# One block from the experts to the mix, and a second-layer blend split in two

## The diff under test

In the second layer, `kept_part` holds the part of the blend that doesn't depend on the aggregate, g*(b - h) + h, made by ScalarE (`negate`) and VectorE (`keep`), and g is multiplied by the degree factor; the blend is then two operations for each feature block (`mix_last`). The tiles of a part are turned before the last feature block of the next part's aggregate, through four banks. ScalarE does a Sqrt on a constant behind its last relu.

The blocks of the experts, of the tiles and of the mix become one block. The first bank's rows are gathered into `back_first` while the second bank computes. The turn of the gates (`gex`) is put ahead of the last expert product. Four strips of A and four bias products go ahead of the first normalised tile, and stay four tiles ahead; the tile's later steps lag one tile less. Eight buffers, not two, hold the diagonals at the end. Code that only moved into `last_sync`, `last_tensor`, `last_scalar`, `last_vector` and `last_gpsimd` is left out.

```diff
+                def keep(eng, w):
+
+                    at, n = PARTS[w]
+                    cols = slice(at, at + n)
+                    for f0 in range(0, KD, 2):
+                        two = (f0, f0 + 1)
+                        for f in two:
+                            eng.wait_ge(negated, KD * w + f + 1)
+                            eng.wait_ge(gated2, KD * chunks_of[w][-1] + f + 1)
+                            eng.tensor_tensor(kept_part[:, f, cols], kept_part[:, f, cols], G[:, f, cols], ALU.mult).then_inc(blended, 1)
+                        for f in two:
+                            eng.wait_ge(blended, KD * w + f + 1)
+                            eng.tensor_tensor(G[:, f, cols], G[:, f, cols], dis_all[:, cols], ALU.mult).then_inc(scaled, 1)
+                        for f in two:
+                            eng.tensor_tensor(kept_part[:, f, cols], kept_part[:, f, cols], XT[:, f, cols], ALU.add).then_inc(kept, 1)
+
...
+                    def mix_last(w, two):
+
+                        at, n = PARTS[w]
+                        cols = slice(at, at + n)
+                        for f in two:
+                            dve.wait_ge(agg_mm[1], KD * w + f + 1)
+                            after(dve, relu[1], KD * w + f - 1)
+                            dve.wait_ge(scaled, KD * w + f + 1)
+                            dve.tensor_tensor(mix[:, f % 2, 0:n], PS[f][:, 0:n], G[:, f, cols], ALU.mult).then_inc(y_done[1], 1)
+                        for f in two:
+                            dve.wait_ge(y_done[1], KD * w + f + 1)
+                            dve.wait_ge(kept, KD * w + f + 1)
+                            dve.tensor_tensor(mix[:, f % 2, 0:n], mix[:, f % 2, 0:n], kept_part[:, f, cols], ALU.add).then_inc(mixed[1], 1)
...
                             low_of(w - 1)
                     low_of(len(PARTS) - 1)
+                    keep(dve, 0)
+                    keep(dve, 1)
                     for w in range(len(PARTS)):
-                        mix_out(1, w)
+                        mix_last(w, (0, 1))
                         if w:
-                            back(w - 1)
-                    back(len(PARTS) - 1)
+                            back(tiles_of[w - 1][0:2])
+                        mix_last(w, (2, 3))
+                        if w:
+                            back(tiles_of[w - 1][2:4])
+                        if w == 0:
+                            keep(dve, 2)
+                    back(tiles_of[len(PARTS) - 1])
 
                 def layers_scalar(act):
                     act.wait_ge(counted, 1)
...
+                    def negate(w):
+                        at, n = PARTS[w]
+                        act.wait_ge(agg_mm[0], KD * len(PARTS))
+                        for f in range(KD):
+                            col = BIAS_COLS["gnn_b2"] + f
+                            act.activation(kept_part[:, f, at:at + n], XT[:, f, at:at + n], ACT.Identity, bias=bcol[:, col:col + 1],
+                                           scale=-1.0).then_inc(negated, 1)
 
...
+                    negate(0)
                     high_of(len(PARTS) - 1)
                     gates_of(len(PARTS) - 1)
+                    negate(1)
+                    negate(2)
                     for w in range(len(PARTS)):
                         relu_out(1, w)
+                    act.activation(std[:, 0:1], eps[:, :], ACT.Sqrt)
 
...
                     aggregate_part(1, 0)
                     for w in range(1, len(PARTS)):
-                        aggregate_part(1, w)
-                        turn_back(w - 1)
+                        aggregate_part(1, w, lambda f: turn_back(w - 1) if f == KD - 1 else None)
...
+                    pool.wait_ge(first_bank.y_out, 16 * ST)
+                    for t in range(NT):
+                        n = rows(t)
+                        pool.indirect_dma_start(
+                            back_first[0:n, t, :], None, expert_out[0],
+                            bass.IndirectOffsetOnAxis(ap=slot[0:n, 2 * t:2 * t + 1], axis=0)).then_inc(got_first, 16)
+                    pool.wait_ge(second_bank.up_mm, ST)
+                    pool.memset(gated_hot[:, :], 1.0).then_inc(ghot_ones, 1)
+                    pool.wait_ge(second_bank.y_out, 16 * ST)
+                    for t in range(NT):
+                        n = rows(t)
+                        after(pool, tail, 2 * (t - RING) + 1)
+                        pool.indirect_dma_start(
+                            back[0:n, t % RING, :], None, expert_out[1],
+                            bass.IndirectOffsetOnAxis(ap=slot[0:n, 2 * t + 1:2 * t + 2], axis=0)).then_inc(got[t], 16)
+                    last_gpsimd(pool)
 
...
-                    sp.wait_ge(first_bank.y_out, 16 * ST)
+                    sp.wait_ge(second_bank.up_mm, ST)
+                    sp.dma_start(wm[:, :, :], a["wm"].rearrange("(k p) f -> p k f", p=P)).then_inc(w3_in, 16)
+                    sp.dma_start(w1[:, :, :], a["l1_w1"].rearrange("(k p) f -> p k f", p=P)).then_inc(w3_in, 16)
+                    sp.dma_start(w2[:, :], a["l1_w2"]).then_inc(w3_in, 16)
+                    sp.dma_start(rows3[:, :], a["bias_rows"].to_broadcast([P, NROW])).then_inc(w3_in, 16)
                     sp.wait_ge(second_bank.y_out, 16 * ST)
+                    sp.wait_ge(lead, 2 * NT)
+                    last_sync(sp)
...
                     turn_h(second_bank, ST - 1)
+                    pe.wait_ge(graph.added, Q)
+                    for t in range(NT):
+                        m = pe.transpose(HOT_PS[t // 4][0:2 * NE, (t % 4) * P:(t % 4 + 1) * P],
+                                         gex[:, 2 * t:2 * t + 2, :].rearrange("p t e -> p (t e)"), ident[:, :])
+                    m.then_inc(ghot_T, 1)
+                    wide = pe.value_load(flag[0:1, 0:1], min_val=0, max_val=1)
                     down(second_bank, ST - 1, e1)
+                    with pe.If(wide > 0):
+                        general.products(pe)
+
...
+                    pe.wait_ge(a_whole, 1)
+                    pe.wait_ge(bias2_in, 16)
+                    pe.wait_ge(ghot, 3)
+                    for t in range(AHEAD):
+                        strip(t)
+                        bias_product(t)
+                    for t in range(NT + 2):
+                        if t + AHEAD < NT:
+                            strip(t + AHEAD)
+                            bias_product(t + AHEAD)
+                        if t == 1:
+                            pe.wait_ge(w3_in, 64)
+                        if 0 <= t - 2:
+                            second_product(t - 2)
+                        if 0 <= t - 1 < NT:
+                            first_product(t - 1)
+                        if t < NT:
+                            turn_normed(t)
+                        if t == NT:
+
...
+                    pe.wait_ge(rows_saved, 3)
+                    last_tensor(pe)
...
+                    dve.wait_ge(got_first, 16 * NT)
+                    for t in range(AHEAD - 1):
+                        strip_part(t)
+                        lead_bias(t)
+                        lead_output(t)
+                    for t in range(NT):
+                        ahead = t + AHEAD - 1
+                        n = rows(t)
+                        dve.wait_ge(got[t], 16)
+                        dve.wait_ge(lead, 2 * t + 2)
+                        dve.scalar_tensor_tensor(out=X[0:n, t, :], in0=back[0:n, t % RING, :],
+                                                 scalar=gate[0:n, 2 * t + 1:2 * t + 2], in1=X[0:n, t, :],
+                                                 op0=ALU.mult, op1=ALU.add).then_inc(tail, 1)
+                        add_eps(t)
+                        dve.wait_ge(tail, 2 * t + 1)
+                        dve.bn_stats(stats[:, t, :], X[:, t, :]).then_inc(tail, 1)
+                        invert(t)
+                        dve.wait_ge(tail, 2 * t + 2)
+                        dve.bn_aggr(mv[:, t, :], stats[:, t, :]).then_inc(aggr, 1)
+                        if ahead < NT:
+                            strip_part(ahead)
+                            lead_bias(ahead)
+                        norm_root(t)
+                        norm(t)
+                        if ahead < NT:
+                            lead_output(ahead)
+                    dve.wait_ge(inv_step, 2 * NT)
+                    for t in range(NT):
+                        after(dve, rows_mm, t - 7)
+                        dve.tensor_scalar(diag[:, t % 8, :], ident[:, :], inv[:, t:t + 1], None, ALU.mult).then_inc(diags, 1)
+                    dve.wait_ge(rows_saved, 3)
+                    last_vector(dve)
 
...
+                    act.wait_ge(a_whole, 1)
+                    for t in range(AHEAD):
+                        strip_parts(t)
+                        if t < 2:
+                            row_sum(t)
+                    act.activation(marked[:, 1:2], eps[:, :], ACT.Sqrt)
+                    for t in range(NT + 2):
```

(163 more changed lines are left out.)

781 lines of the change are left out of this document (290 added, 491 removed).

## The program it belongs to

```python
x = x + gnn0(layernorm(x))      # two layers: h = relu((1-g)*h + g*(agg(h @ W.T) + b)), g = sigmoid(h @ Wr.T + br)
x = x + experts(layernorm(x))   # a shared FFN and two banks of 8 top-1 routed experts, each times its gate
x = x + gnn1(layernorm(x))      # row_sum[src] over edges; messages A and A^T times x @ Wm, W1, layernorm, W2
x = x + mix(layernorm(x))       # two triangular 512x512 products with a gelu between
return x
```

## Where the time went without the edit

| what | measured |
|---|---|
| median of 3 runs | 812.7 us (812.61 to 819.06) |
| profiled execution, its span | 817.44 us, 815.3 us |
| TensorE busy | 732.1 us (90%) |
| VectorE busy | 508.7 us (62%) |
| ScalarE busy | 227.2 us (28%) |
| strip of A, ten transposes, in the steady tiles | 1.31 us |
| bias product of a tile, in the steady tiles | 1.12 us |
| TensorE waits for VectorE's adds to x in the last part of the first graph step | 7.7 us, 3 times |

### Its profile

How to read it: one execution, slowest core, us unless ns; L and a number is a source line. 1 busy time by engine, 2 the same in 40 slices (tenths; PEclk the granted TensorE clock), 3 DMA queues, 4 the chain that set the end, 5 groups by cost and what they waited for, 6 DMA issues and landing times. The chain is left out here.

```text
span 815.3 us, 13105 instructions
## 1 busy us (share of the span) xinstructions
PE 732.1 (90%) x4069; PEld 533.1 (65%) x4070; DVE 508.7 (62%) x1207; ACT 227.2 (28%) x455; POOL 80.6 (10%) x103
## 2 busy tenths in 40 slices
PE   3989998899999987698899999999996799899798
PEld 2545556685957877455577776677773588777565
DVE  5678887676120357467578777577871675268543
ACT  4411113413122011420023232323322675111441
POOL 8000000000000000517101000000004320000000
PEclk9999999999999998699999999999997799999999
DMA  9920000000030000755558433322225320200002
GB/s 299 405 93 0 1 1 2 0 2 0 1 126 0 1 0 1 226 190 194 185 187 274 150 103 129 123 86 91 77 78 185 107 72 1 104 0 0 25 27 75
DMA packets 39963, 73.81 MB, mean 91 GB/s; under 512 B 3599, under 2 KB 13651, under 8 KB 39658
## 3 DMA queue, kind: packets, MB, share of 16 engines
q1 hardware_dynamic: 35010, 57.18, 20.5%
q0 software_dynamic: 4496, 15.49, 5.5%
q10 hardware_dynamic: 408, 0.50, 0.2%
HBM read 47.65 MB, written 25.51 MB: 90 GB/s over the span
## 5 line engine op out<-in xcount | busy, mean ns | idle before, releaser
L316 PEld LDWEIGHTS PS<-hot_key_a,hot_w_a 128*128 128x128 bf16 x972 | 72.8, 98 | 30.2 <-issue 21.6
L316 PE MATMUL PS<-hot_key_a,hot_w_a 128*128 128x160 bf16 x972 | 87.5, 233 | 5.5 <-DVE hot_w_a L203 2.2
L203 DVE TENSOR_TENSOR hot_w_a<-hot_src_a,part 128x768 bf16<-128x768 bf16 x162 | 85.8, 554 | 8.3 <-DVE hot_key_a L196 5.3
L417 PE MATMUL PS<-XT,w_gate 128*128 128x256 f32 x320 | 86.5, 393 | 0.0
L435 PE MATMUL PS<-w_gnn,XT 128*128 128x512 f32 x160 | 78.6, 617 | 2.3 <-DMA w_gnn<-in_gnn_w 2.3
L1544 PE MATMUL PS<-W,xgT 128*128 x272 | 65.8, 385 | 2.0 <-ACT xgT L1655 2.0
L1559 PE MATMUL PS<-W,hT 128*128 x136 | 65.4, 603 | 0.9 <-ACT hT L1664 0.8
L417 PEld LDWEIGHTS PS<-XT,w_gate 128*128 128x128 f32 x320 | 55.6, 193 | 5.6 <-issue 1.4
L316 PEld LDWEIGHTS PS<-hot_key_c,hot_src_c 128*128 128x128 bf16 x324 | 26.1, 99 | 46.2 <-issue 20.7
L1544 PEld LDWEIGHTS PS<-W,xgT 128*128 128x128 f32 x272 | 49.0, 190 | 7.9 <-issue 2.7
L639 DVE TENSOR_TENSOR mix<-PS,dis_all 128x512 f32<-128x512 f32 (+1 forms) x24 | 14.0, 594 | 60.1 <-PE PS L734 59.2
(11 more groups left out here) (273 smaller groups left out, 1284.8 us busy)
## 6 DMA issues: line engine op xcount, KB each, us to landing
routed<-zeros SPq DMA_DIRECT2D x2, 4352.0 KB, 26.4
xg<-routed SPq DMA_DIRECT2D x34, 256.0 KB, 2.7
expert_out<-yo SPq DMA_DIRECT2D x34, 256.0 KB, 2.1
W<-in_W_sp SPq DMA_DIRECT2D x16, 512.0 KB, 8.7
X<-in_x SPq DMA_DIRECT2D x8, 512.0 KB, 6.3
W<-in_W_fq POOLq DMA_DIRECT2D x8, 512.0 KB, 5.0
W<-in_W_fq SPq DMA_DIRECT2D x8, 512.0 KB, 4.6
w_gnn<-in_gnn_w SPq DMA_DIRECT2D x2, 1024.0 KB, 14.7
```

The lines of the kernel that those rows point to most:

```text
L203: return dve.tensor_tensor(to.rearrange("p r (m t) -> p r m t", t=2), hot.rearrange("p r (m t) -> p r m t", t=2), pairs(part[:, m, :, :, : ...
L316: mm = pe.matmul(self.bank(i, p)[:, 0:KW], rows[:, r, :], self.hot_key[:, p, r, :], start=(j == 0 and (s == 0 or not self.weighted)), stop ...
L417: m = pe.matmul(PS[4 + g % 2][:, 0:CH], w_gate[l][:, k, g * P:(g + 1) * P], XT[:, k, ds(c * CH, CH)], start=(k == 0), stop=(k == KD - 1))
```

## A guess before measuring

VectorE was taken as the limit at the end of the first graph step (8 us less); the stretch from the experts' last row copy to the mix was to give 18 us. Sum 26 us, so 787 us, range 780 to 798 us.

## Timing with the edit

Faster: a run takes 3.0% less time than it did.

The changed kernel takes 791.1 us (median of 4 runs, 789.72 to 791.99), the kernel before 814.77 us in the same comparison: a ratio of 0.9702, 95% interval 0.9653 to 0.975. It is faster by 3.0%. The profiled execution took 790.7 us, span 788.8 us.

The account below looks back on a forecast made before the run.

Parts of the forecast that it names:

- 8 us from the end of the first graph step: End of the first graph step, VectorE the limit: TensorE's 7.7 us of waits mostly go; 8 us less.
- turning tiles inside the aggregate: End of the first graph step: tiles turned inside the aggregate, named as part of that stretch's 8 us.
- The table load taken ahead: End of the first graph step: a table load done earlier, counted within that stretch's 8 us.
- The first tile 8 us earlier behind the experts: After the experts' last row copy (616.46 us): first normalised tile turned near 628.5 instead of 636.84, 8 us earlier.
- the missing meeting: Between experts and tiles: no block's end there, one of two reasons given for the first tile's 8 us.
- one bank's rows already there: Between experts and tiles: one bank's rows gathered beforehand, the other reason given for the first tile's 8 us.
- 6 us from the strips ahead: First to tenth tile: two more strips and bias products done ahead, the last four tiles carry neither; 6 us less.
- the 2 us each that were forecast: Last tiles: about 2 us less for each of three or four without strip and bias product (1.31 + 1.12 us).
- 4 us from the tail to the mix: Tenth tile to mix, 11 us: loses the diagonals' ping-pong and the meeting of engines; 4 us less.
- The way to the slower side: Prepared blend delays second layer's first aggregate, early gathers and strips delay last expert tiles: 822 us; slower by over 1%: 0.03.

## Review

### Why the prediction was right, and where its terms were off

787 us was predicted, with a range of 780 to 798 us, and 791.1 us was measured. The main cause of the gain is that TensorE stands still for less time, and runs at half clock for less time, at two places: at the end of the first graph step, where it waited for VectorE, and between the experts and the second graph step, where a meeting of all engines stood in front of the second graph step's first work. With the first place put back alone the kernel took 801.1 us, 10.0 more (9.2 in that stretch of the trace); with a meeting put back alone at the second it took 802.6 us, 11.5 more (10.6 in the trace from the experts' last row copy to the mix). The two stretches together are 23.8 us shorter in the trace of the change (9.1 and 14.7).

- **8 us from the end of the first graph step: right in size and mechanism.** It measured 9.1 us in the trace and 10.0 us in the time. VectorE was the limit: TensorE's 7.7 us of waits for its adds are gone, with one wait of 1.6 us for a relu of ScalarE in their place, and with the four-operation blend and two banks put back they were there again. The step named beside it, turning tiles inside the aggregate, is hardly part of the cause: with the turns put behind the aggregates again the stretch was 0.7 us longer and the kernel took 791.9 us. The shorter blend and the four banks were not tried apart. The table load taken ahead was hardly worth anything: from the start of the last pair of statistics to the first normalised tile the trace shows 4.44 us before (328.05 to 332.49) and 4.01 us after (318.48 to 322.49), since before the change the load (1.28 us from 330.40) ran beside the last step of the statistics (0.77 us from 330.44).
- **The first tile 8 us earlier behind the experts: the term mis-sized, with a reason in it that was worth little.** 12 us from the last row copy to the first tile was forecast; before it took 20.4 us, after it took 14.9, so 5.5 us were gained. The first gather behind the copy starts 3.1 us after it instead of 5.9, its rows are used 7.2 us later instead of 8.0, and the tile is turned 4.7 us after that instead of 6.4. One reason given, the missing meeting, held: with a meeting put back alone the first tile came 25.8 us after the copy. The other, "one bank's rows already there", gave about 1 us at most: with both banks' rows gathered late, and VectorE's queue ordered so that nothing waits behind them, the kernel took 791.9 us and the first tile 15.9 us. What the forecast did not price is the wait for the second bank's rows, which is there with or without the other bank: they were first used 10.2 us after the last copy in the changed kernel, and 10.5 us with both gathered late. The first gather takes 7.2 us from its issue to its use (609.51 to 616.69). The Trainium skill, page "DMA: Bandwidth & Descriptors", section "Anatomy of one DMA — SWDGE (gpsimd) path", gives 2.0 us plus the bytes over 436 thousand per us for one transfer; an estimate by that page for 256 KB is 2.6 us. The trace doesn't agree here: the bank's ten gathers landed 3.3 to 7.2 us after their issue, with a median of 3.4, and the measurement decides. The 7.2 us are the first one's, with three more gathers and the weight loads in flight at a DMA share of 0.98 from 609 to 614 us; whether moving the weight loads would shorten it was not tried.
- **6 us from the strips ahead: measured 4.8 us, with a loss in it that was not forecast.** The tiles from first to tenth took 44.0 us instead of 48.9. Five strips stood ahead of the first tile instead of two, so the last four tiles carry none and come every 3.63 us; before, the last alone did, and the others came every 5.38 us. Three more tiles without a strip save 1.75 us each, 5.3 us together, near the 2 us each that were forecast, and the tile behind the first one comes 1.1 us sooner (6.46 us for 7.56). But the four tiles between take 5.50 or 6.02 us each instead of 5.38, 1.5 us more in all, at full clock: in the slower ones the strip takes 1.62 us instead of 1.26, and the bias product then waits 0.15 us for VectorE. Why the new order slows them stays open. With two strips fewer ahead the ten tiles took 51.6 us and the kernel 798.6 us.
- **4 us from the tail to the mix: measured 4.4 us** (11.1 us before, 6.7 us after). No run took the diagonals' eight buffers and the missing meeting apart there, but the traces do: TensorE's wait for the meeting was 2.1 us, and the products with the diagonals take 2.2 us to the next product instead of 3.9.
- **The outcome 4 us above the forecast.** The two stretches gave 9.1 + 14.7 = 23.8 us in the trace, of the 26 us forecast, and the medians, 814.77 and 791.1 us, differ by 23.7 us: some 2 us less, the sum of errors both ways (1.1 us more, 2.5 and 1.2 less, 0.4 more). The other 2 us are the starting point: the forecast took its 26 us off 812.7 us, and the kernel before has a median of 814.77 us in the comparison with the changed kernel. That the two profiled spans differ by 26.5 us, nearly the forecast, is luck: 2.7 us of it lie in stretches for which the forecast had nothing.
- **The way to the slower side didn't come.** It was that the prepared blend and the early gathers would hold up TensorE. VectorE's prepared blend lies where it waited for TensorE: from 260 to 280 us VectorE is busy for 16.7 us instead of 5.8, and TensorE for all 20 in both kernels. (Its 36 operations replace 24 of the blend; VectorE has 13 instructions more in all, not 36.) And the expert stretch takes 283.96 us, as it did (283.97), with the first bank's gathers inside it.

### What to carry to other kernels

An early transfer is worth something only if the wait that ends last is that transfer's: here the second bank's rows came 10.2 us after the last row copy with the first bank's rows there and 10.5 us without, and moving adds in VectorE's queue was worth more (798.1 to 791.9 us) than moving the transfer (791.9 to 791.1 us). Parts of a change price each other: four strips ahead gain 7.5 us against two, but with a meeting of engines before them they run at half clock ahead of the first tile and the kernel takes 11.5 us more. And a meeting makes every engine wait for the slowest: here mostly for a store that TensorE had no need of, as the first gather, which waits for it too, starts 3.1 us after the last row copy without a meeting and 4.2 us with one. So price work that is put ahead at the clock that the stretch will have, and look for the pause before it.

### What the runs showed that was not expected

Once TensorE's clock had fallen, it stayed down for longer than the pause itself. In the run with the meeting put back, TensorE waited 4.7 us, the granted clock was 0.72 from 609 to 614 us and then 0.50, the lower of its two levels (1.2 and 2.4 GHz), until 634 us, while strips, bias products and at the end the first tile's turn kept it busy for all of those 20 us; with the first products of the tiles behind it, it was 0.89 from 634 to 639 us. The first tile, counted from the last row copy, came 10.9 us later than without the meeting. A strip took 2.40 us at the lower level and 1.31 us at the upper one, a bias product 2.07 and 1.12 us. The Trainium skill, page "TensorE: Matmul & The Clock Gate", Part 1, says that the throttled clock is the default state and that activity releases it. The rows agree as far as the fall behind a pause goes; busy as TensorE was, the release didn't come in the 20 us behind it.
